# Deeper rings of raw units, upper parts and lower parts, with a smaller reserve for GpSimd's DMA descriptors

## The chip, the cores and the metric

The kernel runs on 8 cores of one Trainium2 chip, one launch, with no exchange between the cores. The metric is the device time in microseconds of the slowest core, median of the runs. A profile is of one execution and shows its slowest core.

## The reference

Shapes: `x` is 4096 x 128, `adj` is 4096 x 4096, all float32.

```python
h = relu(layernorm(x))
coefs = exp(-evals * clip(t, 1e-8))[:, None]
x = x + adj @ (coefs * (adj.T @ h))            # spectrum, then diffuse
h = relu(layernorm(x))
w = where(adj < 1, exp(-(1/adj - 1)**2 / (2 * 0.5**2)), 0)
x = x + w @ (h @ W + B)                        # message
```

## The kernel before

Each core computes 512 of the 4096 output rows, and computes the spectrum and the first residual for all rows by itself, so that it reads the matrix nearly twice: 128 + 112 loads of 512 KB. The work is one list of units of 128 x 1024 values: spectrum units (in three segments of columns), diffuse units (eight chunks of 512 rows; those of chunk 0 come from blocks that were kept on the core, in `own`), and message units (also from `own`, no load). SyncE loads a unit into a ring `raw`. ScalarE copies it, rounded, to a ring `hi` (upper part), VectorE subtracts to a ring of lower parts, and TensorE makes six matmuls of it; units called whole skip both and are multiplied as float32 from `raw` in four matmuls. A `raw` slot comes free when the lower part is made, or, for a whole unit, when TensorE has used it. A slot of upper or lower part comes free when TensorE has used the unit that many split units earlier. Every engine goes through the list in order, with the smaller work (layer norms, weights, transposes) put at fixed places of it.

Of the kernel before, what the change touches and what calls it, by code (L numbers as in the profile page):

```python
# [9 lines left out]
F32R = mybir.dt.float32r  # L10
# [10 lines left out]
P = 128  # L21
# [10 lines left out]
UNIT = PIECES * BANK  # L32
# [2 lines left out]
GROUPS = TILES // PIECES  # L35
assert BANKS * BANK == N and ROWS == BANK and NCORES * ROWS == N

RAW = 7
HI = 5
LO = 3  # L40
MSG_CHUNKS = 5
EPS = 1e-5
T_MIN = 1e-8
# [196 lines left out]


def build_program():
    nc = bass.Bass("TRN2", target_bir_lowering=False)
    adj_nat = nc.dram_tensor("adj_nat", [STRIPS, TILES, P, UNIT], F32, kind="ExternalInput").ap()
    adj_t = nc.dram_tensor("adj_t", [LAST, GROUPS, P, UNIT], F32, kind="ExternalInput").ap()
    x_in = nc.dram_tensor("x_in", [P, TILES, C], F32, kind="ExternalInput").ap()
# [8 lines left out]
    def sb(name, shape, dtype=F32):  # L255
        return ctx.enter_context(nc.sbuf_tensor(name, shape, dtype))

    def sem(name):
        return ctx.enter_context(nc.semaphore(name))


    raw = sb("raw", [P, RAW, UNIT])
    hi = sb("hi", [P, HI, UNIT], F32R)
    own = sb("own", [P, GROUPS, UNIT])
    x = sb("x", [P, TILES, C])

    node_hi = sb("node_hi", [P, TILES - len(WHOLE_TILES), C], F32R)
    node_lo = sb("node_lo", [P, TILES - len(WHOLE_TILES), C], F32R)

    s_hi = sb("s_hi", [P, TILES - len(WHOLE_K), C], F32R)  # L270
    s_lo = sb("s_lo", [P, TILES - len(WHOLE_K), C], F32R)
# [1 line left out]
    h_whole = sb("h_whole", [P, len(WHOLE_TILES), C])  # L273
    s_whole = sb("s_whole", [P, len(WHOLE_K), C])

    lo_slot = sb("lo_slot", [P, UNIT], F32R)

    work = sb("work", [P, LANES * UNIT])

# [22 lines left out]
    small_here = sem("small_here")  # L302
    raw_here = [sem(f"raw_here{i}") for i in range(RAW)]
    own_turned = sem("own_turned")
# [48 lines left out]
    def last_tiles(tensor):  # L353

        return tensor[:, -(UNIT // C):, :].rearrange("p t c -> p (t c)")

    lo_slots = {False: [lo_slot[:, :], last_tiles(s_hi), last_tiles(s_lo)],
                True: [lo_slot[:, :], last_tiles(node_hi), last_tiles(node_lo)]}  # L360

    assert len(lo_slots[True]) == LO and max(WHOLE_K) < TILES - UNIT // C
    assert MSG_CHUNKS * BLOCK + UNIT // C <= TILES - len(WHOLE_TILES)

    def lo_of(u):
        return lo_slots[u > H_END][NTH_SPLIT[u] % LO]

    def hi_of(u):
        return hi[:, NTH_SPLIT[u] % HI, :]

# [14 lines left out]
    def raw_of(u):  # L385
        return raw[:, NTH_LOADED[u] % RAW, :]

# [42 lines left out]
    def wait_source(eng, u):  # L430
# [6 lines left out]
        else:  # L437

            eng.wait_ge(raw_here[NTH_LOADED[u] % RAW], 16 * (NTH_LOADED[u] // RAW + 1))

    def wait_hi_slot(eng, u):
        if NTH_SPLIT[u] >= HI:

            eng.wait_ge(unit_used, SPLIT[NTH_SPLIT[u] - HI] + 1)


    moved = [u for u in SPLIT if u > H_END][:LO]

    def wait_lo_slot(eng, u):
        if u in moved:  # L450

            eng.wait_ge(unit_used, H_END + 1)
        elif NTH_SPLIT[u] >= LO:

            eng.wait_ge(unit_used, SPLIT[NTH_SPLIT[u] - LO] + 1)

# [6 lines left out]
    def wait_split(eng, u):  # L463

        if is_whole(u):

            eng.wait_ge(unit_used, u + 1)
        else:

            wait_lo(eng, u)  # L470
# [16 lines left out]
    with ctx, nc.Block() as block:  # L487

        @block.sync
        def _(sp):  # L490
            for u in range(END):
# [11 lines left out]
                n = NTH_LOADED[u]  # L503
                if n >= RAW:

                    before = LOADED[n - RAW]
                    wait_split(sp, before)
# [414 lines left out]
```

## Time and profile before

| | us |
|---|---|
| median of 3 runs | 472.04 (470.34 to 472.15) |
| span of the profiled execution, slowest core | 470.5 |
| spans of the 8 cores | 462.0 to 470.5 |
| TensorE matmul busy | 435.5 (93%) |
| VectorE busy | 373.6 (79%) |
| ScalarE busy | 360.2 (77%) |
| DMA queue of the loads, share of 16 engines | 84.0% |

In this profile DMA packets moved 128.82 MB, 274 GB/s over the span. The busy time of TensorE is modelled at the ends of its matmuls, so that a full stretch need not be its best rate. The chain that ended last is 54% TensorE, 21% DMA, 8% VectorE, 6% ScalarE.

### The profile page before, as it was taken

What the parts mean: (1) busy time and instruction counts of PE and PEld (TensorE: products, weight loads), DVE (VectorE), ACT (ScalarE), POOL (GpSimd) and SP (SyncE); (2) the same over time, 40 slices, a digit from 0 to 9 for tenths busy, and PEclk for the clock granted to TensorE, in tenths of its full rate; (3) what the DMA queues carried; (4) which work ended last, traced back from release to release, by engine and by line L of the source; (5) the groups of instructions that cost most, each with busy time, mean ns of one, the idle gap of its engine ahead of it and who ended that gap; (6) DMA issues with size and microseconds to landing.
All of it is one profiled execution on the core that took longest, in us unless ns stands there. A gap on an engine that the chain in (4) does not pass through costs nothing.

```text
span 470.5 us, 7424 instructions; the slowest of 8 cores (462.0 to 470.5 us)
## 1 busy us (share of the span) xinstructions
PE 435.5 (93%) x1836; PEld 319.7 (68%) x1836; DVE 373.6 (79%) x538; ACT 360.2 (77%) x462; POOL 0.8 (0%) x8
## 2 busy tenths in 40 slices
PE   3799889999989999999999999899998999989995
PEld 3687556566777777787776766667666675757864
DVE  2799778778788789897877898868877976757893
ACT  5497687577689889989875897878988965649591
POOL 0000000000000000000000000000000000000000
PEclk9899999999999999999999999999999999999999
DMA  6989999999999798798987978998999999995000
GB/s 192 307 237 303 318 302 348 332 324 321 340 330 311 215 318 294 235 298 284 315 257 277 296 243 287 310 315 271 307 337 309 320 295 333 318 316 214 1 1 22
DMA packets 36472, 128.82 MB, mean 274 GB/s; under 512 B 4304, under 2 KB 4560, under 8 KB 36432
## 3 DMA queue, kind: packets, MB, share of 16 engines
q1 hardware_dynamic: 36432, 128.35, 84.0%
q8 instruction: 17, 0.28, 0.3%
q14 instruction: 23, 0.19, 0.2%
HBM read 128.07 MB, written 0.26 MB: 273 GB/s over the span
## 4 chain that ended last, share of the span: by engine, by line
PE 54%; DMA 21%; DVE 8%; issue 8%; ACT 6%; SPq 2%; DVEq 0%; ACTq 0%
PE ps L843 13%; DMA raw<-adj_nat 12%; PE ps L837 12%; PE ps L838 12%; PE ps L830 12%; DMA raw<-adj_t 8%; ACT hi L647 4%; DVE lo_slot L784 2%; PE ps L796 2%; PE ps L860 1%; DVE s_hi L784 1%; ACT rows L552 1%; DVE node_lo L784 1%; DVE s_lo L784 1%; PE ps L889 1%
## 5 line engine op out<-in xcount | busy, mean ns | idle before, releaser
L647 ACT ACTIVATE hi<-raw 128x1024 fp32r<-128x1024 f32 x201 | 207.9, 1053 | 72.9 <-DMA raw<-adj_t 36.2
L837 PE MATMUL ps<-hi,node_hi 128*128 128x512 f32 x280 | 114.3, 408 | 4.2 <-ACT hi L647 3.3
L838 PE MATMUL ps<-hi,node_lo 128*128 128x512 f32 x280 | 109.7, 392 | 0.0
L784 DVE TENSOR_TENSOR lo_slot<-raw,hi 128x1024 fp32r<-128x1024 f32 x65 | 79.3, 1220 | 15.5 <-ACT hi L647 11.0
L837 PE MATMUL ps<-hi,s_hi 128*128 128x512 f32 x176 | 80.8, 459 | 0.0
L838 PE MATMUL ps<-hi,s_lo 128*128 128x512 f32 x176 | 68.9, 391 | 0.0
L837 PEld LDWEIGHTS ps<-hi,node_hi 128*128 128x128 f32 x280 | 52.9, 189 | 19.4 <-issue 9.2
L830 PE MATMUL ps<-raw,s_whole 128*128 128x512 f32 x140 | 65.8, 592 | 0.0
L784 DVE TENSOR_TENSOR s_hi<-raw,hi 128x1024 fp32r<-128x1024 f32 x42 | 51.2, 1220 | 13.2 <-ACT hi L647 9.5
L838 PEld LDWEIGHTS ps<-hi,node_lo 128*128 128x128 f32 x280 | 52.9, 189 | 11.4 <-issue 1.2
L784 DVE TENSOR_TENSOR s_lo<-raw,hi 128x1024 fp32r<-128x1024 f32 x42 | 51.3, 1220 | 9.0 <-ACT hi L647 5.6
L784 DVE TENSOR_TENSOR node_lo<-raw,hi 128x1024 fp32r<-128x1024 f32 x27 | 33.0, 1222 | 20.1 <-ACT hi L647 14.7
L837 PEld LDWEIGHTS ps<-hi,s_hi 128*128 128x128 f32 x176 | 33.1, 188 | 12.1 <-issue 6.5
L838 PEld LDWEIGHTS ps<-hi,s_lo 128*128 128x128 f32 x176 | 33.1, 188 | 11.9 <-issue 6.4
L784 DVE TENSOR_TENSOR node_hi<-raw,hi 128x1024 fp32r<-128x1024 f32 x25 | 30.5, 1218 | 12.3 <-ACT hi L647 12.0
L830 PEld LDWEIGHTS ps<-raw,s_whole 128*128 128x128 f32 x140 | 25.7, 189 | 18.9 <-issue 16.8
L843 PE MATMUL ps<-lo_slot,node_hi 128*128 128x512 f32 x90 | 28.6, 399 | 3.5 <-DVE lo_slot L784 3.5
L647 ACT ACTIVATE hi<-own 128x1024 fp32r<-128x1024 f32 x27 | 27.7, 1051 | 2.6 <-PE ps L843 2.5
L860 PE MATMUL ps<-ident,raw 128*128 128x128 f32 x128 | 19.3, 305 | 11.1 <-DMA raw<-adj_nat 11.1
L843 PE MATMUL ps<-s_lo,node_hi 128*128 128x512 f32 x84 | 26.6, 398 | 2.6 <-DVE s_lo L784 2.5
L843 PE MATMUL ps<-s_hi,node_hi 128*128 128x512 f32 x84 | 26.7, 399 | 1.8 <-DVE s_hi L784 1.7
L552 ACT ACTIVATE rows<-x,shift,rstd 128x128 f32<-128x128 f32 x64 | 26.3, 482 | 2.4 <-DVE shift L695 2.4
(78 smaller groups left out, 501.2 us busy)
## 6 DMA issues: line engine op xcount, KB each, us to landing
raw<-adj_nat SPq DMA_DIRECT2D x128, 512.0 KB, 7.5
raw<-adj_t SPq DMA_DIRECT2D x112, 512.0 KB, 6.7
x<-x_in SPq DMA_DIRECT2D x8, 256.0 KB, 8.5
out<-x SPq DMA_DIRECT2D x1, 256.0 KB, 2.0
w_sb<-w_in SPq DMA_DIRECT2D x1, 64.0 KB, 7.1
b_sb<-b_in SPq DMA_DIRECT2D x1, 64.0 KB, 8.5
ev_sb<-evals SPq DMA_DIRECT2D x1, 16.0 KB, 7.4
t_sb<-t_in SPq DMA_DIRECT2D x1, 0.5 KB, 7.1
```

The source lines that it names most:

```text
L552: last = nc.scalar.activation(rows[:, p, i], src[:, i], ACT.Identity, bias=shift[:, p, i:i + 1], scale=rstd[:, p, i:i + 1])
L647: nc.scalar.activation(hi_of(u), source(u), ACT.Copy).then_inc(hi_done, 1)
L784: nc.vector.tensor_tensor(lo_of(u), source(u), hi_of(u).bitcast(F32), ALU.subtract).then_inc(lo_done, 1)
L796: last = nc.tensor.transpose(ps[:, dst, i * P:(i + 1) * P], src(i), ident[:, :])
L830: last = nc.tensor.matmul(ps[:, bank, :], still, source(u)[:, i * BANK:(i + 1) * BANK], start=first, stop=stop)
L837: nc.tensor.matmul(ps[:, bank, :], still_hi[:, tile, :], moving, start=first, stop=False)
L838: nc.tensor.matmul(ps[:, bank, :], still_lo[:, tile, :], moving, start=False, stop=False)
L843: last = nc.tensor.matmul(ps[:, bank, :], still_hi[:, tile, :], lo[:, i * BANK:(i + 1) * BANK], start=False, stop=stop)
L860: last = nc.tensor.transpose(ps[:, keep_bank(n) + j // BLOCK, j % BLOCK * P:(j % BLOCK + 1) * P], raw_of(v)[:, j * P:(j + 1) * P], ident[: ...
L889: last = nc.tensor.matmul(ps[:, MSG_BANK, i * C:(i + 1) * C], rows[:, m % 2, i, :], w_sb[:, :], start=True, stop=True)
```

## The change

The reserve in each partition for descriptors of GpSimd's DMAs is set to 1 KB; the kernel starts no DMA on GpSimd. `raw` has 8 slots (4 KB a partition each) for 7, `hi` 7 for 5, and the lower parts 4 for 3, of which two lie in `lo_slot` and two, as before, in the ends of tensors that are free in that stage. The order of the list and the places of all other work stay.

```diff
-RAW = 7
-HI = 5
-LO = 3
+RAW = 8
+HI = 7
+LO = 4
...
-    nc = bass.Bass("TRN2", target_bir_lowering=False)
+    nc = bass.Bass("TRN2", target_bir_lowering=False, dynamic_dma_scratch_size=1024)
...
-    lo_slot = sb("lo_slot", [P, UNIT], F32R)
+    lo_slot = sb("lo_slot", [P, 2, UNIT], F32R)
...
-    lo_slots = {False: [lo_slot[:, :], last_tiles(s_hi), last_tiles(s_lo)],
-                True: [lo_slot[:, :], last_tiles(node_hi), last_tiles(node_lo)]}
+    lo_slots = {False: [lo_slot[:, 0, :], lo_slot[:, 1, :], last_tiles(s_hi), last_tiles(s_lo)],
+                True: [lo_slot[:, 0, :], lo_slot[:, 1, :], last_tiles(node_hi), last_tiles(node_lo)]}
```

## Rows read from the trace of the kernel before

**Rows 1.** Stretches: length, busy us of PE, PEld, DVE, ACT, POOL, clock, DMA share, GB/s.
```profile
90.00:120.00 30.00, 27.79 (x113) 20.08 (x112) 24.05 (x26) 23.95 (x31) 0.00 (x0) 1.00 1.00 324
...
180.00:210.00 30.00, 30.00 (x139) 24.27 (x137) 27.58 (x28) 27.70 (x35) 0.00 (x0) 1.00 0.80 266
...
270.00:300.00 30.00, 28.39 (x116) 19.57 (x115) 25.78 (x44) 25.36 (x34) 0.00 (x0) 1.00 0.86 271
300.00:330.00 30.00, 29.35 (x117) 20.23 (x116) 24.88 (x39) 23.89 (x31) 0.00 (x0) 1.00 0.94 296
...
440.00:470.50 30.50, 24.72 (x114) 18.91 (x112) 21.52 (x33) 15.58 (x22) 0.00 (x0) 0.99 0.03 9
```

**Rows 2.** The queue's own waits: us in total, times, longest us.
```profile
SPq L467 <- PE ps L830: 103.2, 38, 5.5
SPq L461 <- DVE lo_slot L784: 66.8, 50, 3.1
```

**Rows 3.** Waits of the engines, whole span: us in total, times, longest us.
```profile
ACT hi L647 <- DMA raw<-adj_t: 36.2, 30, 3.4
```

## The prediction

> Three stages have different limits. Up to about 150 us the loads bind: from 90 to 120 us DMA is fully busy at 324 GB/s [rows 1], and more slots fetch nothing sooner there. From 150 to 240 us TensorE binds, with 30.00 of 30 us, and DMA is only 80% busy at 266 GB/s [rows 1], because the loads wait for slots: 103.2 us in all for whole units and 66.8 us for one of the lower parts [rows 2]. After 240 us the two are nearly even, and they take turns: from 270 to 300 us TensorE leaves 1.6 us and DMA 14% unused, about 4.2 us, and from 300 to 330 us 0.65 us and 6%, about 1.8 us [rows 1], while the upper part waits 36.2 us for these loads over the run [rows 3].
>
> The change adds no work. A raw slot comes free when the lower part is made, so how far loads may run ahead of TensorE goes by raw slots plus lower slots: 10 units before, 12 after. The two further upper slots alone free no raw slot. A unit of 0.524 MB takes 1.6 us at 324 GB/s. Loads that go two units further ahead in the TensorE stage are then 3.2 us earlier when the loads bind next. The 6.0 us of unused DMA between 270 and 330 us [rows 1] come partly back as well, some 2 us, because the stalls of each side are short against a deeper ring. The tail after 440 us, with DMA at 3% [rows 1], stays or gains a little from lower parts made ahead. The sum is 3.2 + 2, about 5 us: 467 us.
>
> The strongest way to the other side: more transfers in flight on all eight cores make each land later where DMA is already full [rows 1], the first units and the rows of x among them, and order in the tail is disturbed; the slowest core would then end near 476 us.
>
> I predict 467 us, 8 times in 10 between 461 and 472.5. Chances: faster by over 0.5% 0.62, within 0.5% 0.28, slower by over 0.5% 0.10.

## The result, and the profile after

The kernel with the change takes 465.1 us in the median (463.48 to 465.31, four runs), the kernel before, beside it on the same chip, 472.1 us (470.34 to 472.47). The ratio is 0.9847 with a 95% interval of 0.9807 to 0.9887, so it is faster by about 7 us. The profiled execution took 463.48 us; its slowest core spans 462.0 us, and the eight cores 456.6 to 462.0 us.

The same five stretches of the kernel after, which answer to [rows 1] (the last one ends at 462.0 us):

```profile
90.00:120.00 30.00, 28.82 (x118) 21.10 (x117) 23.84 (x27) 23.98 (x32) 0.00 (x0) 1.00 1.00 338
180.00:210.00 30.00, 30.00 (x138) 24.32 (x137) 29.01 (x29) 27.43 (x35) 0.00 (x0) 1.00 0.84 282
270.00:300.00 30.00, 30.00 (x126) 21.57 (x125) 26.92 (x48) 25.91 (x34) 0.00 (x0) 1.00 0.88 280
300.00:330.00 30.00, 29.97 (x122) 21.11 (x121) 24.84 (x39) 25.38 (x33) 0.00 (x0) 1.00 1.01 323
...
440.00:470.50 30.50, 16.49 (x76) 12.07 (x74) 13.76 (x19) 11.16 (x16) 0.00 (x0) 0.98 0.02 9
```

From 270 to 300 us TensorE now has 30.00 us busy where it had 28.39, with 126 matmuls where it had 116, and from 300 to 330 us 122 for 117. The stretch from 180 to 210 us does as much work as before (138 matmuls for 139).

The waits that answer to [rows 2] (the queue's own) and [rows 3] (the engines'), kernel after:

```profile
SPq L467 <- PE ps L830: 105.7, 37, 7.0
SPq L461 <- DVE lo_slot L784: 89.3, 69, 5.5
```

```profile
ACT hi L647 <- DMA raw<-adj_t: 24.4, 26, 2.3
```

The loads wait for the slots of whole units as long as before (105.7 us for 103.2). The lower parts' 89.3 us can't be set beside 66.8 us, since two of four lower slots now bear that name; under all names together the loads waited 209.9 us for lower parts before and wait 182.5 us now. At the other end, ScalarE waits 24.4 us for loads of `adj_t` where it waited 36.2. The page's chain, kernel after:

```profile
PE 64%; DMA 15%; ACT 8%; DVE 6%; issue 5%; SPq 1%; ACTq 0%; DVEq 0%
```

DMA has 15% of the span for 21%, TensorE 64% for 54%.

Where the time went can be read off one line of the kernel: L610 copies the sum of a chunk of 512 rows, once for each of the eight chunks. The rows give count, durations, and the start of the first and the last; kernel before, then after, slowest core of each:

```profile
L610 ACT ACTIVATE rows<-ps x8: 572/578/600, 273.3 to 442.3; 128x512 f32<-128x512 f32 x8
```

```profile
L610 ACT ACTIVATE rows<-ps x8: 574/588/604, 269.9 to 434.0; 128x512 f32<-128x512 f32 x8
```

Up to the first copy 3.4 us are gained (273.3 - 269.9), between the first and the last 4.9 us (169.0 for 164.1), and behind the last 0.2 us (28.2 for 28.0, with the spans 470.5 and 462.0). So there are two places, and the tail is not one of them. How much each place gives is better read from TensorE on all cores than from a copy on one: on these two cores TensorE itself ended chunk 0 only 0.9 us earlier (270.7 and 269.8 us). As the mean of the eight cores, by the signal that TensorE gives when it has used a unit, it ended the first segment of the spectrum 2.1 us earlier (124.7 and 122.6 us), chunk 0 also 2.1 us (269.7 and 267.6) and the last chunk 7.2 us (438.5 and 431.3); the spans are 7.5 us shorter (466.8 and 459.3). So 2.1 us are gained in the first 125 us and kept, 5.1 us between the ends of the first and the last chunk, and 0.3 us behind.

The early place is the first 30 us. Kernel before, then after, slowest cores:

```profile
0.00:30.00 30.00, 18.92 (x99) 16.62 (x100) 18.02 (x47) 17.29 (x29) 0.77 (x8) 0.94 0.78 235
```

```profile
0.00:30.00 30.00, 17.93 (x94) 15.43 (x95) 16.85 (x45) 16.06 (x27) 0.77 (x8) 0.94 0.84 250
```

Over all eight cores the mean rate in that stretch is 246.9 GB/s before and 265.5 after. The difference of 18.6 GB/s over 30 us is 0.56 MB, just over one load of 0.524 MB. The granted clock of the slowest cores is 0.94 in both rows. TensorE is busy for only 18.92 of these 30 us in the kernel before, the ring fills, and the load queue waits (35.5 us in the first 60); with one slot more, one more load is in. From 30 to 120 us the slowest cores move 321 and 322 GB/s, so by estimate that load is a lead of about 1.7 us (0.56 MB at 322 GB/s). The landings bear it out: as the mean of the eight cores the 16th load lands 1.7 us earlier (38.9 and 37.2 us) and the 71st 2.1 us (132.5 and 130.4).

The later place is an interplay that the trace of the kernel before shows at the first chunk ends. Stretches of 4 us, kernel before:

```profile
270.00:274.00 4.00, 3.43 (x16) 2.50 (x14) 3.98 (x5) 4.00 (x6) 0.00 (x0) 1.00 0.43 169
274.00:278.00 4.00, 3.96 (x20) 3.40 (x21) 4.00 (x5) 2.96 (x4) 0.00 (x0) 1.00 0.84 242
...
282.00:286.00 4.00, 4.00 (x17) 2.69 (x16) 3.05 (x8) 2.75 (x5) 0.00 (x0) 1.00 0.65 140
...
290.00:294.00 4.00, 4.00 (x17) 2.50 (x16) 2.79 (x4) 4.00 (x7) 0.00 (x0) 1.00 1.01 336
```

And ScalarE's timeline there (start, length, what, and in brackets the idle time before it with what ended it):

```profile
283.80 1.04 ACT L647 ACTIVATE hi<-raw 128x1024 fp32r<-128x1024 f32 x1
288.26 1.06 ACT L647 ACTIVATE hi<-raw 128x1024 fp32r<-128x1024 f32 x1 [3.42 <-DMA raw<-adj_t]
```

From 270 to 274 us DMA is 43% busy, from 282 to 286 us 65%, because the slots of the ring are held: from 266 to 290 us the load queue waits 19.8 of 24 us for one. At 284.8 us ScalarE then finds no unit and stands 3.42 us. TensorE still has units at that time (4.00 of 4 us in the last two rows). The lag reaches it later: from 288.26 us ScalarE goes through its list without a gap, and TensorE then stands 1.00 us for one of its copies. ScalarE's copy, then TensorE's wait for it (us in total, times, longest us):

```profile
296.82 0.57 ACT L622 ACTIVATE rows<-ps 128x512 f32<-128x512 f32 x1
```

```profile
PE ps L889 <- ACT rows L622: 1.0, 1, 1.0
```

DMA idle for want of a slot, and some us later engines idle for want of data: that is a ring too short for the swings of its users.

### The profile page after: what moved, and what is told of

The parts are those of the page before. It is cut to its first block, busy times and chain, and to the rows that moved or that the text cites. A ratio compares the mean times of both kernels' runs of the same rounds, so it can differ in the third digit from the quotient of the medians.

```text
span 462.0 us, 7420 instructions; the slowest of 8 cores (456.6 to 462.0 us)
## 1 busy us (share of the span) xinstructions
PE 433.7 (94%) x1836; PEld 320.4 (69%) x1836; DVE 373.2 (81%) x538; ACT 358.9 (78%) x462; POOL 0.8 (0%) x8
## 4 chain that ended last, share of the span: by engine, by line
PE 64%; DMA 15%; ACT 8%; DVE 6%; issue 5%; SPq 1%; ACTq 0%; DVEq 0%
PE ps L830 16%; PE ps L843 15%; PE ps L837 14%; PE ps L838 14%; DMA raw<-adj_nat 11%; ACT hi L647 4%; DMA x<-x_in 2%; PE ps L860 2%; DVE lo_slot L784 2%; PE ps L796 2%; DMA raw<-adj_t 2%; PE ps L889 1%; ACT rows L552 1%; DVE node_lo L784 1%; DVE s_lo L784 1%
## 5 line engine op out<-in xcount | busy, mean ns | idle before, releaser
L647 ACT ACTIVATE hi<-raw 128x1024 fp32r<-128x1024 f32 x201 | 207.2, 1053 | 53.3 <-DMA raw<-adj_t 24.4
L784 DVE TENSOR_TENSOR lo_slot<-raw,hi 128x1024 fp32r<-128x1024 f32 x101 | 122.8, 1222 | 34.9 <-ACT hi L647 25.4
L843 PE MATMUL ps<-lo_slot,node_hi 128*128 128x512 f32 x138 | 43.8, 399 | 6.0 <-DVE lo_slot L784 5.9
L784 DVE TENSOR_TENSOR s_hi<-raw,hi 128x1024 fp32r<-128x1024 f32 x31 | 37.9, 1223 | 6.6 <-ACT hi L647 5.3
L784 DVE TENSOR_TENSOR s_lo<-raw,hi 128x1024 fp32r<-128x1024 f32 x31 | 37.9, 1221 | 4.7 <-ACT hi L647 2.3
L843 PEld LDWEIGHTS ps<-lo_slot,node_hi 128*128 128x128 f32 x138 | 24.8, 189 | 16.4 <-issue 11.8
L784 DVE TENSOR_TENSOR node_hi<-raw,hi 128x1024 fp32r<-128x1024 f32 x19 | 23.2, 1222 | 8.3 <-ACT hi L647 6.0
L784 DVE TENSOR_TENSOR node_lo<-raw,hi 128x1024 fp32r<-128x1024 f32 x19 | 23.2, 1222 | 6.2 <-PE ps L843 4.8
L843 PE MATMUL ps<-lo_slot,s_hi 128*128 128x512 f32 x90 | 27.8, 390 | 0.0
L860 PEld LDWEIGHTS ps<-ident,raw 128*128 128x128 f32 x128 | 17.0, 158 | 14.9 <-issue 13.6
```

The lines of the kernel that those rows point to most:

```text
L647: nc.scalar.activation(hi_of(u), source(u), ACT.Copy).then_inc(hi_done, 1)
L784: nc.vector.tensor_tensor(lo_of(u), source(u), hi_of(u).bitcast(F32), ALU.subtract).then_inc(lo_done, 1)
L843: last = nc.tensor.matmul(ps[:, bank, :], still_hi[:, tile, :], lo[:, i * BANK:(i + 1) * BANK], start=False, stop=stop)
L860: last = nc.tensor.transpose(ps[:, keep_bank(n) + j // BLOCK, j % BLOCK * P:(j % BLOCK + 1) * P], raw_of(v)[:, j * P:(j + 1) * P], ident[: ...
```

## The experiments

Four kernels, timed in one series beside the kernel before on one chip. That chip was slower: the kernel before took 476.02 us there (473.96 to 478.66, 13 runs), so ratios are compared, and a ratio times 472.1 us is the time to set beside the expectations. All four keep the 1 KB reserve.

**raw8: only the raw ring is deeper.**

```diff
-RAW = 7
+RAW = 8
```

> Only the raw ring is deeper (8 for 7); upper parts stay at 5, lower parts at 3. Before 472.1 us, with the whole change 465.1 us. A, the raw ring binds, because the slot of a whole unit is held until TensorE has used it and no upper or lower slot shortens that: most of the gain is here, 465 to 467.5 us, and the wait of the upper part for the loads of adj_t after 250 us falls from 34 us to about 25. B, as predicted, raw and lower slots count alike: half of the gain, about 468.5 us. C, the upper slots matter, since ScalarE is released from waiting for TensorE: 470.5 to 472 us.

Measured: 468.23 us (467.99 to 470.15), ratio 0.9845 (0.9795 to 0.9894), which is 464.8 us on the first base. This is the whole gain, not half of it; B and C fall. A's range is missed by 0.2 us, well inside the interval.

**hi7lo4: the other part alone.**

```diff
-HI = 5
-LO = 3
+HI = 7
+LO = 4
```

(`lo_slot` and the list of lower slots as in the change.)

> The other part alone: 7 upper slots and 4 lower ones, the raw ring stays at 7. A: 470 to 472 us, with the wait for the loads of adj_t near 34 us. B: half of the gain, about 468.5 us. C: 465 to 467 us.

Measured: 475.7 us (472.9 to 479.92), ratio 1.0002 (0.9964 to 1.004), 472.2 us on the first base. Two further upper slots, a lower one and the smaller reserve are together worth nothing that can be measured while the raw ring has 7 slots; half of the gain (B, 468.5 us) and all of it (C) lie outside the interval, and A (470 to 472 us) is missed by 0.2 us.

**raw8lo4: the whole change but for the upper slots.**

```diff
-RAW = 7
-LO = 3
+RAW = 8
+LO = 4
```

> The whole change but for the upper slots, which stay at 5. A and B: the same time as the whole change, 464.5 to 466 us (ratio 0.983 to 0.988). C: 469 to 472 us.

Measured: 468.9 us (468.03 to 469.65), ratio 0.9849 (0.9801 to 0.9897), 465.0 us on the first base. The same as the raw slot alone (0.9845) and as the whole change (0.9847): with 8 raw slots too, the upper slots add nothing that can be measured, nor does the lower one.

**raw10: all of the new room in the raw ring.**

```diff
-RAW = 7
+RAW = 10
```

> All of the new room goes to the raw ring: 10 slots for 7, upper parts 5 and lower parts 3 as before. A: better than the whole change, 460 to 463 us, since whole units get three units of room more. B: 13 units of room ahead for the 12 of the whole change, so about 463.5 us, no more than 1.6 us better than it. C: 470 to 472 us. Against all three: with ten loads under way the transfers could crowd each other and the first units come later; then over 467 us.

Measured: 465.17 us (464.61 to 465.72), ratio 0.9772 (0.9725 to 0.9818), 461.3 us on the first base, as A has it. On the same chip it is 3.1 us below the kernel with 8 raw slots, and the runs of the two don't overlap. It is 3.7 us below the kernel with 8 raw and 4 lower slots, where B, with 13 units of room for 12, allowed 1.6. The first added slot gave 7.8 us there (476.0 to 468.2), the next two together 3.1 us.

Now the traces of the four. The line L610 again, for 8 raw slots alone, for the upper and lower slots alone, and for 10 raw slots:

```profile
L610 ACT ACTIVATE rows<-ps x8: 575/588/602, 273.8 to 438.5; 128x512 f32<-128x512 f32 x8
```

```profile
L610 ACT ACTIVATE rows<-ps x8: 573/578/599, 276.6 to 446.4; 128x512 f32<-128x512 f32 x8
```

```profile
L610 ACT ACTIVATE rows<-ps x8: 572/577/601, 271.5 to 436.0; 128x512 f32<-128x512 f32 x8
```

The seven chunks take 164.7, 169.8 and 164.5 us: with one raw slot more as after the change (164.1), with the other slots alone as before it (169.0). The means of the eight cores agree: from the end of chunk 0 to that of the last on TensorE they are 165.2, 170.0 and 163.5 us (before 168.8, after 163.7). The first segment of the spectrum ends at 124.9, 126.9 and 123.7 us. Ten slots thus gain in both places over eight, about 1 us early and 1.7 us between the chunks. The first 30 us of the same three kernels:

```profile
0.00:30.00 30.00, 17.16 (x76) 14.45 (x77) 15.02 (x44) 13.73 (x23) 0.77 (x8) 0.83 0.81 240
```

```profile
0.00:30.00 30.00, 17.62 (x75) 14.69 (x76) 14.94 (x43) 13.59 (x22) 0.77 (x8) 0.83 0.80 227
```

```profile
0.00:30.00 30.00, 18.69 (x98) 16.61 (x99) 18.36 (x47) 17.63 (x29) 0.77 (x8) 0.94 0.86 254
```

Here too the raw slot makes the difference: the mean of the eight cores is 258.6 GB/s with 8 raw slots and 241.3 with the upper and lower slots alone, 17.3 GB/s apart, 0.52 MB in 30 us, one load; the granted clock of the two cores shown is 0.83 in both (with 10 slots it is 0.94). With 8 raw and 4 lower slots the mean is 257.1 GB/s, with 10 raw slots 269.3.

The waits from 250 to 430 us, with 8 raw slots alone:

```profile
ACT hi L647 <- DMA raw<-adj_t: 24.6, 27, 2.8
...
ACT hi L647 <- PE ps L843: 4.4, 4, 2.0
```

and with the upper and lower slots alone:

```profile
ACT hi L647 <- DMA raw<-adj_t: 36.9, 30, 3.4
...
ACT hi L647 <- PE ps L843: 1.2, 3, 0.6
ACT hi L647 <- PE ps L830: 1.0, 2, 0.5
```

In the latter ScalarE waits 36.9 us for loads and 2.2 us for TensorE; in the kernel before, in the same stretch, it was 33.9 and 4.3 us. Further upper slots can only shorten the second, and it is small. With the raw slot the first is 24.6 us, 12.3 us less than with the other slots on the same chip.

A last reading goes over all loads of chunks 2 to 7 on all cores: the mean time from issue to landing, and from landing to the issue of the next load into the same slot.

| kernel | split units, us | whole units, us | a load each |
|---|---|---|---|
| before, 7 slots | 6.5 + 4.6 | 7.4 + 6.1 | 1.69 us |
| upper and lower slots alone, 7 | 6.7 + 4.5 | 7.5 + 6.2 | 1.71 us |
| raw slot alone, 8 | 7.6 + 5.0 | 7.6 + 6.7 | 1.65 us |
| 10 raw slots | 8.8 + 6.9 | 8.7 + 8.8 | 1.63 us |

The last column is the mean round of a slot (11 split and 5 whole units in 16) over the number of slots; before, (11 x 11.1 + 5 x 13.5) / 16 / 7. The second row is the telling one: in these chunks one lower slot and two upper ones more did not bring a raw slot free any sooner.

How far the loads run ahead can be counted in the traces as well: loads issued, less the loaded units that TensorE has used, as the mean of the eight cores, in the last segment of the spectrum (where TensorE binds) and in chunks 2 to 6.

| kernel | last segment, its middle | chunks 2 to 6 |
|---|---|---|
| before | 7.7 | 6.9 |
| upper and lower slots alone | 8.5 | 6.9 |
| raw slot alone | 8.8 | 8.0 |
| raw and lower slot | 9.5 | 8.0 |
| the whole change | 9.5 | 8.1 |
| 10 raw slots | 10.8 | 10.0 |

So a lower slot does let the loads run further ahead where TensorE binds, but this brings no time: the kernel with the upper and lower slots alone is no faster. In the chunks only raw slots count. Theory A laid too much on the whole units: their slots go round in 13.5 us for 11.1, but they are 5 of 16 in these chunks, and in the first 30 us, where one slot was worth one load as well, nearly all units are split.

## Why the prediction was right in direction and size, and wrong in what brings it

The main cause is the eighth raw slot. With it alone the kernel took 0.9845 of the time before (0.9795 to 0.9894), the whole change 0.9847; with the seven upper and four lower slots and the smaller reserve, but seven raw slots, it took 1.0002 (0.9964 to 1.004).

- *Faster, about 5 us, because loads can run further ahead where they and TensorE take turns.* The direction held, and the time of 465.1 us lies within the range of 461 to 472.5 and 1.9 us below the 467 forecast. That the number came so near is in part luck: 2.1 us were gained early, where nothing was expected, and the term of 3.2 us did not come from what it was put down to.
- *From 150 to 240 us the loads wait for slots, 103.2 us in all for whole units and 66.8 us for one of the lower parts.* The wait is there, but these figures are of the whole run, and the first belongs elsewhere: of the 103.2 us, 10.7 lie between 150 and 240 us and 89.0 between 250 and 430 us, where the raw slot counts. From 150 to 240 us the loads wait mostly for lower parts, 55.4 us.
- *How far loads run ahead goes by raw slots plus lower slots, 10 before and 12 after.* This step failed where the time is gained. By it the raw slot and the lower slot would each give half. The raw slot gave everything, with or without the lower one (0.9849 with it). In the last segment of the spectrum, where TensorE binds, the lower slot did count: the loads were 7.7 units ahead of TensorE before, 8.5 with the added upper and lower slots alone, 8.8 with the raw slot alone and 9.5 with the raw and the lower slot. But in chunks 2 to 6 the numbers are 6.9, 6.9, 8.0 and 8.0: there only the raw slot counts. The reason is that a lower slot can bring a raw slot free sooner only where VectorE stands waiting for lower slots. From 250 to 430 us it waited 3.7 us for them and 31.1 us for ScalarE, in the kernel before; with the added upper and lower slots alone, a split unit's raw slot came free 4.5 us after its data had landed, for 4.6 before, and a whole unit's after 6.2 for 6.1. A whole unit uses no lower slot, and its raw slot is held until TensorE is done with it; and since SyncE issues in order, the loads behind it wait as well.
- *The two further upper slots free no raw slot.* This held: the time with five upper slots (0.9849, with eight raw and four lower) is that with seven (0.9847). From 250 to 430 us ScalarE waited 4.3 us for TensorE with five upper slots and the old raw ring and 2.2 us with seven, but 33.9 and 36.9 us for loads.
- *Up to about 150 us the loads bind, and more slots fetch nothing sooner there.* This step failed at its start. It was read from the stretch of 90 to 120 us, where DMA is full before and after; but in the first 30 us DMA was not full (78% on the slowest core before, 84% after). The mean of the eight cores moved 18.6 GB/s more there (265.5 for 246.9), one load each, by estimate a lead of about 1.7 us, and the later loads keep it: the 71st lands 2.1 us earlier. TensorE ended the first segment of the spectrum 2.1 us earlier, and still 2.1 us at the end of chunk 0. It goes by the raw slot: the same stretch has 258.6 GB/s with the raw slot alone and 241.3 with the other slots alone.
- *3.2 us from two units further ahead at one handover, and about 2 us from shorter stalls, after 240 us.* The sum of 5 us for this stage was right (5.1 us between the ends of the first and the last chunk, mean of the eight cores), its parts were not: one raw slot brings it, 1.0 to 1.3 us in each of the chunks 2, 3, 4 and 7 (chunk 2 took TensorE 25.5 us for 26.7), and not two units further ahead, 3.2 us at one handover. As the mean of the eight cores those chunks took 168.8 us before and 163.7 after, 165.2 with the raw slot alone and 170.0 with the other slots alone. With the raw slot alone ScalarE's waits for loads from 250 to 430 us are 24.6 us, with the other slots alone 36.9. The stalls that get shorter look like this in the kernel before: from 270 to 274 us DMA is only 43% busy for want of a slot, at 284.8 us ScalarE stands 3.42 us for want of data, and at 296.7 us TensorE stands 1.00 us for a copy of ScalarE, which has worked without a gap since that stall.
- *The tail stays.* Held: 28.3 us behind the end of the last chunk before, 28.0 after, as the mean of the eight cores.
- *The other side, more transfers under way that make each land later.* They do land later (split units of chunks 2 to 7 land 6.5 us after the issue with seven raw slots, 7.6 with eight, 8.8 with ten), but the rate does not fall, and the time falls all the same.

As the mean of the eight cores the sum is 2.1 us up to the end of chunk 0, 5.1 us from there to the end of the last chunk and 0.3 us behind: the 7.5 us between the mean spans of 466.8 and 459.3 us. That the chunks 5 and 6 give only 0.3 us of it together stays unexplained. The smaller reserve was not run alone; the ratio of 1.0002, with it and the other slots, shows no effect of it, unless the two cancel, and its use is the room. The Trainium skill (SBUF — State Buffer, section "SBUF size: 192, 224, or 256?") gives that reserve as 16 KiB a partition for descriptors of DMAs from GpSimd; the change's four further slots of 4 KB are 16 KB a partition, and no run here shows the reserve's size itself.

## What to carry to other kernels

When several rings follow one another, add slots to the one whose lack ends the waits: read who waits for what at the consumer (ScalarE, 36.2 us for loads), not only at the ring that is full. Look at the DMA share in short stretches: a 4 us stretch at 43% followed by an engine that waits for data says that the load ring is too short, and a mean of 86% over 30 us hides it; the start of a run wants the same look. Here all the new room in the raw ring would have been the better use: ten raw slots with the old upper and lower parts took 0.9772 of the time before (0.9725 to 0.9818), though the second and third added slot together gave 3.1 us where the first gave 7.8.

## What the runs showed of the hardware

Loads into a deeper ring land later without loss: from issue to landing a split unit's 512 KB took 6.5 us with seven raw slots, 7.6 with eight and 8.8 with ten (chunks 2 to 7), while the rate from 300 to 420 us, as the mean of the eight cores, was 317, 323 and 322 GB/s. At that rate a load takes 1.6 us, so by estimate these are the times of four to five and a half loads: the time to landing is largely the queue ahead of a load, and a longer one is no sign that transfers suffer. The Trainium skill (DMA: Bandwidth & Descriptors, section "Specifications") puts the limit of HBM for a core at about 358 GB/s; the traces agree in that no stretch of 30 us on the slowest cores is above 339 GB/s, however many slots there are; single stretches of 4 us show more, up to 366 GB/s from 286 to 290 us in the kernel before.
